# Rotation partners of queries and keys: by transfers within SBUF in place of a second projection

### What does this kernel compute?

```python
def _rotate_half(x):
    x1, x2 = jnp.split(x, 2, axis=-1)
    return jnp.concatenate([-x2, x1], axis=-1)
...
q = (x @ wq).reshape(B, S, HEADS, HEAD_DIM).transpose(0, 2, 1, 3)
k = (x @ wk).reshape(B, S, HEADS, HEAD_DIM).transpose(0, 2, 1, 3)
q = q * cos + _rotate_half(q) * sin
k = k * cos + _rotate_half(k) * sin
```

### What does the change do?

The second weight sets and their setup go. Of q and k only one projection is made; ScalarE copies it from PSUM to SBUF (slots 0 and 2 of `rope`). GpSimd multiplies the copy by the cosine table (`qc`, `kc`). The sync engine issues 8 transfers of 16 partitions for each of q and k, which fetch the row half a head away into slots 1 and 3; VectorE multiplies these in place by a sine table that now carries the sign (`qs`, `ks`), and GpSimd adds (`qa`, `ka`). The order changes with it: the rotary k is projected between the values of the last pair and the scores of the next (a new place 2), and the sums come two pairs later than before. The context load is issued at the start of a job's turn on the sync engine.

```diff
-        ROTARY: (((), ("st",)), ((), ("ap",)), ((), ("xT",)), ((), ("k", "kr", "ap3")))},
+        ROTARY: (((), ("st",)), ((), ("ap",)), ((), ("xT",)), ((), ("ap3",), ("k", "kc")))},
...
-        ROTARY: ((("q",), ("qr",)), ((), ("v",)), ((), ()), ((), ()))},
+        ROTARY: ((("q", "qc"), ()), (("ks", "ka"), ("v",)), (("qs", "qa"), ()), ((), ()))},
...
@@ walk
                 attend(n - 1, SUB - 1)
+            steps(steps_at(n, p, 2))
             if following[0] < N_JOBS:
...
@@ sync
+        def load_partners(n):
+            t, half = TILE_OF[n], ROWS // 2
+            for name, raw, loaded in (("k", 2, k_partner), ("q", 0, q_partner)):
+                u = used(name, n)
+                sp.wait_ge(ring_drained[u.bank], u.drained())
+                for h in range(2):
+                    for g in range(GROUPS):
+                        to, of = ROWS * g + half * h, ROWS * g + half * (1 - h)
+                        sp.dma_start(rope[to:to + half, raw + 1, :], rope[of:of + half, raw, :]).then_inc(loaded, 16)
...
         for n in range(N_JOBS):
+            if n + 3 < N_JOBS and KIND_OF[n + 3] == CROSS and TILE_OF[n + 3] >= 2:
+                load_ctx(TILE_OF[n + 3])
             if n + 2 < N_JOBS:
+                if KIND_OF[n + 2] == ROTARY:
+                    load_partners(n + 2)
                 spread_keys(n + 2)
...
@@ tensor
-                     (CROSS, "k"): w_xqk[0:CE, 1, :], (ROTARY, "q"): w_f[:, 0, :], (ROTARY, "k"): w_f[:, 1, :],
-                     (ROTARY, "qr"): w_f[:, 3, :], (ROTARY, "kr"): w_f[:, 4, :]}[kind, name]
+                     (CROSS, "k"): w_xqk[0:CE, 1, :], (ROTARY, "q"): w_f[:, 0, :], (ROTARY, "k"): w_f[:, 1, :]}[kind, name]
...
@@ scalar
+            elif kind == ROTARY and name in ("q", "k"):
+                ins = nc.scalar.activation(rope[:, 0 if name == "q" else 2, :], ps_g[:], ACT.Copy)
...
@@ vector
+            elif name in ("ks", "qs"):
+                dve.wait_ge(k_partner if name == "ks" else q_partner, 2 * GROUPS * 16 * (t + 1))
+                k = 3 if name == "ks" else 1
+                V.tensor_tensor(by_seq(rope[:, k, :]), by_seq(rope[:, k, :]), table(C_SIN), ALU.mult)\
+                 .then_inc(k_signed if name == "ks" else q_signed, 1)
...
-                    k = ("q", "qr", "k", "kr").index(name)
-                    V.tensor_tensor(by_seq(rope[:, k, :]), by_seq(ps_g[:]), table(C_SIN if k % 2 else C_COS), ALU.mult)\
-                     .then_inc(drained, 1)
...
@@ gpsimd
-                if name == "kr":
+                if name == "kc":
                     wait(pool, kbd_loaded[r], 16 * SLOTS * (n // 2))
-                    G.tensor_tensor(kS[r][:], rope[:, 2, :], rope[:, 3, :], ALU.add).then_inc(k_rotated, 1)
+                    G.tensor_tensor(by_seq(kS[r][:]), by_seq(rope[:, 2, :]), table(C_COS), ALU.mult).then_inc(k_scaled, 1)
...
+            elif name == "ka":
+                pool.wait_ge(k_scaled, t + 1)
+                pool.wait_ge(k_signed, t + 1)
+                G.tensor_tensor(kS[r][:], kS[r][:], rope[:, 3, :], ALU.add).then_inc(k_rotated, 1)
```

More of the change, by code:

```diff
@@ L63 @@
 BANKS = 4
-C_ID, C_ROT, C_LOW, C_COS, C_SIN, C_MASK, C_IOTA, C_BLK = 0, 128, 256, 384, 448, 512, 640, 648
+C_ID, C_LOW, C_COS, C_SIN, C_MASK, C_IOTA, C_BLK = 0, 128, 256, 320, 384, 512, 520
 C_ROW = C_BLK + BLOCKS
@@ L76 @@
 PIECES = 3 * EXPERTS
-def slot_row(c):
-    h, d = divmod(c, D)
-    return h // SLOTS * ROWS + d * SLOTS + h % SLOTS
 def by_slot(w):
@@ L98, in constants @@
     c[:, C_ID:C_ID + P] = np.eye(P)
[L99 to L105, removed]
     c[:, C_LOW:C_LOW + P] = np.triu(np.ones((P, P)), 1)
@@ L110, in constants @@
     c[:, C_COS:C_COS + SEQ] = np.tile(np.repeat(np.cos(emb).T, SLOTS, axis=0), (GROUPS, 1))
-    c[:, C_SIN:C_SIN + SEQ] = np.tile(np.repeat(np.sin(emb).T, SLOTS, axis=0), (GROUPS, 1))
+    signed = np.sin(emb).T * np.where(np.arange(D) < D // 2, -1.0, 1.0)[:, None]
+    c[:, C_SIN:C_SIN + SEQ] = np.tile(np.repeat(signed, SLOTS, axis=0), (GROUPS, 1))
     q, k = np.arange(P)[:, None] % QUARTER, np.arange(SEQ)[None, :]
@@ L172 @@
 TABLES_A, TABLES_B = ("ta0", "ta1", "ta2"), ("tb0", "tb1", "tb2", "tb3", "tb4")
-SETUP_AT = {(0, 1): ("turn",), (0, 2): ("rotate",)}
+SETUP_AT = {(0, 1): ("turn",)}
 SECOND_AT = {(0, 1): ("xT",), (1, 0): ("k",), (1, 1): ("q",), (2, 0): ("v",)}
@@ L176 @@
 TABLES_AT = {(N_JOBS - 2, SUB - 1): "ta0", (N_JOBS - 1, 0): "ta1"}
-NOT_ON_PE = ("st", "ap", "ap3", "st2", "ap2", "pl", "w1") + CHOICE + MOVES + TABLES_A + TABLES_B
+ROTATION = ("kc", "ks", "ka", "qc", "qs", "qa")
+NOT_ON_PE = ("st", "ap", "ap3", "st2", "ap2", "pl", "w1") + ROTATION + CHOICE + MOVES + TABLES_A + TABLES_B
 def steps_at(n, p, place):
@@ L191, in steps_at @@
         elif 0 <= n + away < N_JOBS and not (away == -2 and n == N_JOBS - 1 and p > 0):
-            for name in STEPS[away][KIND_OF[n + away]][p][place]:
-                yield name, n + away
+            for names in STEPS[away][KIND_OF[n + away]][p][place:place + 1]:
+                for name in names:
+                    yield name, n + away
     if place == 1:
@@ L370, in _build @@
     w_given_f = sb("w_given_f", [P, 2, P])
-    w_turned = sb("w_turned", [P, 2, P])
     w_a = sb("w_a", [P, 4, P])
@@ L375, in _build @@
     w2 = sb("w2", [P, 2, P])
-    w_f = sb("w_f", [P, 6, P])
+    w_f = sb("w_f", [P, 4, P])
     w_r = sb("w_r", [P, EXPERTS])
@@ L506, in _build @@
     b2_added = sem("b2_added")
+    q_partner, k_partner = sem("q_partner"), sem("k_partner")
+    q_scaled, k_scaled = sem("q_scaled"), sem("k_scaled")
+    q_signed, k_signed = sem("q_signed"), sem("k_signed")
     q_rotated = sem("q_rotated")
@@ L549, in in_turn, with table, by_seq @@
         dve.wait_ge(dve_chain, chain[0])
+    def table(c):
+        return const[:, c:c + SEQ].unsqueeze(1).broadcast_to([P, 2 * SUB, SEQ])
+    def by_seq(ap):
+        return ap.rearrange("p (b q) -> p b q", q=SEQ)
     numbers = const[:, C_IOTA:C_IOTA + EXPERTS].unsqueeze(1).broadcast_to([P, SUB, EXPERTS])
@@ L981, in _ @@
         loads = [(w_given_f[:, 0, :], a["L0_ffn_wq"]), (w_given_f[:, 1, :], a["L0_ffn_wk"]),
-                 (w_f[:, 2, :], a["L0_ffn_wv"]), (w_f[:, 5, :], a["L0_ffn_wo"])]
+                 (w_f[:, 2, :], a["L0_ffn_wv"]), (w_f[:, 3, :], a["L0_ffn_wo"])]
         loads += [(cols[:, 5:6], column("L0_ffn_g1")), (cols[:, 6:7], column("L0_ffn_g2"))]
@@ L1046, in _ @@
                     load_piece(m)
-            if n + 3 < N_JOBS and KIND_OF[n + 3] == CROSS and TILE_OF[n + 3] >= 2:
-                load_ctx(TILE_OF[n + 3])
         experts_sp(sp)
@@ L1101, in use @@
                 pe.wait_ge(const_ready, 1)
-            elif name == "rotate":
-                drained(used("turn", n))
             elif name == "oT":
@@ L1117, in use @@
                 drained(used("cT" if kind == CROSS and name != "q" else "xT", n))
-            if (name, t) == ("kr", 0):
-                drained(used("rotate", 0))
             free(u)
@@ L1125, in use @@
             elif name == "turn":
[L1126 to L1132, removed]
+                last = mm(ps_g[:, 0:2], ident_slots[:], cols[:, 0:2], start=True, stop=True)
             elif name == "oT":
@@ L1137, in use @@
             elif name == "wo":
-                w = w_a[:, 3, :] if kind == SELF else w_f[:, 5, :]
+                w = w_a[:, 3, :] if kind == SELF else w_f[:, 3, :]
                 for s in range(SUB):
@@ L1308, in use @@
                 apply_third(n)
-            elif name in ("turn", "rotate"):
+            elif name == "turn":
                 u = used(name, n)
-                turned = ring[u.bank][:, 0:2 * P].rearrange("p (k c) -> p k c", c=P)
                 act.wait_ge(ring_filled, u.filled())
[L1313 to L1317, removed]
+                nc.scalar.activation(bias_qk[:], ring[u.bank][:, 0:2], ACT.Copy).then_inc(ring_drained[u.bank], 1)
             elif name in ("lg", "rk"):
@@ L1330, in use @@
                       .then_inc(ring_drained[u.bank], 1)
-            if name in MOVES + CHOICE + TABLES_A + TABLES_B or name in ("turn", "rotate", "pl", "w1", "st", "ap", "ap3", "st2", "ap2", "wo", "ff", "lg", "rk", "qr", "kr") or (kind == ROTARY and name in ("q", "k")):
+            if name in MOVES + CHOICE + TABLES_A + TABLES_B + ROTATION or name in ("turn", "pl", "w1", "st", "ap", "ap3", "st2", "ap2", "wo", "ff", "lg", "rk"):
                 return
@@ L1336, in use @@
                 return
-            if name == "k":
+            if kind == ROTARY and name in ("q", "k"):
+                wait(act, q_rotated if name == "q" else k_rotated, TILE_OF[n])
+            elif name == "k":
                 wait(act, kbd_loaded[r], 16 * SLOTS * (n // 2))
@@ L1423, in stats_of @@
             last.then_inc(mv_ready, 1)
[L1425 to L1429, removed]
         def cast_weights():
@@ L1466, in use @@
                 table_b_dve(dve, name)
-            elif name in ("wo", "ff", "qr", "kr") or (kind == ROTARY and name in ("q", "k")):
```

(27 more changed lines are left out.)

### Where does the old version spend its time?

The page is one execution under the profiler, slowest core; times in us unless marked ns, Lnnn a source line. Parts: engine busy times, 40 slices in busy tenths (PEclk is TensorE's granted clock), DMA queues, the critical chain, the costliest instruction groups (busy, mean ns, idle before and its releaser), DMA issues.

```text
span 652.1 us, 29845 instructions
## 1 busy us (share of the span) xinstructions
PE 587.4 (90%) x12373; PEld 459.2 (70%) x12373; DVE 469.3 (72%) x1134; ACT 379.9 (58%) x759; POOL 261.9 (40%) x370
## 2 busy tenths in 40 slices
PE   3889999989999999799998989997799999999990
PEld 1556667666766676566676666756599999999990
DVE  3548888777879778779898898989856673433562
ACT  3345566656665656476756666464467666766750
POOL 6100101010122123244536476574337877754451
PEclk9989999989999998799999999998989999999995
DMA  4132413120100100001011000110123122432445
GB/s 129 57 100 64 117 46 104 31 83 16 36 16 19 32 20 22 20 27 44 25 39 37 15 31 32 36 40 6 45 69 89 58 87 75 111 100 65 136 139 173
DMA packets 45267, 38.98 MB, mean 60 GB/s; under 512 B 11552, under 2 KB 37728, under 8 KB 45136
## 3 DMA queue, kind: packets, MB, share of 16 engines
q1 hardware_dynamic: 36736, 24.22, 12.9%
q0 software_dynamic: 4320, 8.92, 4.2%
q10 hardware_dynamic: 4080, 3.93, 2.0%
HBM read 18.75 MB, written 12.01 MB: 47 GB/s over the span
## 4 chain that ended last, share of the span: by engine, by line
PE 60%; DVE 21%; issue 7%; POOL 6%; DMA 3%; ACT 1%; SPq 1%; POOLq 0%; DVEq 0%; ACTq 0%
PE ps_s L826 12%; PE ring L1205 9%; PE ring L1167 7%; PE ps_s L1193 7%; DVE rmax L1393 7%; PE ring L834 6%; DVE shifted L1397 6%; PE ring L1221 5%; PE ring L1066 3%; PE ps_s L1180 2%; PE ring L1075 2%; POOL moved_dram L1597 2%; PE ring L1147 2%; PE ring L1143 2%; DVE stats L1417 2%
## 5 line engine op out<-in xcount | busy, mean ns | idle before, releaser
L1252 ACT ACTIVATE probsT<-ring 128x512 f32<-128x512 f32 x192 | 104.6, 594 | 137.2 <-PE ring L1205 137.1
L1393 DVE TENSOR_REDUCE rmax<-ps_s 128x16 f32<-128x1024 f32 x96 | 117.2, 1221 | 27.3 <-PE ps_s L1193 26.7
L1397 DVE TENSOR_TENSOR shifted<-ps_s,rmax 128x1024 f32<-128x1024 f32 x96 | 117.6, 1225 | 9.8
L1205 PEld LDWEIGHTS ring<-const,shifted 128*128 128x128 f32 x768 | 85.7, 145 | 42.3 <-issue 41.9
L1205 PE MATMUL ring<-const,shifted 128*128 128x128 f32 x768 | 109.3, 287 | 3.3 <-DVE room L1483 3.2
L1221 PEld LDWEIGHTS ring<-vbd,probsT 128*32 128x32 f32 x6144 | 64.1, 112 | 45.5 <-issue 29.4
L923 DVE TENSOR_TENSOR room<-room,ps_s 128x384 f32<-128x384 f32 x71 | 39.3, 554 | 76.4 <-PE ring L834 59.1
L790 POOL DMA_INDIRECT y_dram<-room x71 | 70.2, 989 | 53.7 <-DVE room L928 40.3
L826 PE MATMUL ps_s<-room 128*128 128x128 f32 x648 | 83.1, 279 | 1.3 <-issue 0.8
L1221 PE MATMUL ring<-vbd,probsT 128*32 128x18 f32 x6144 | 73.3, 188 | 9.2 <-issue 5.5
L826 PEld LDWEIGHTS ps_s<-room 128*128 128x128 f32 x648 | 78.3, 195 | 1.9 <-issue 1.2
(11 more groups left out here) (187 smaller groups left out, 924.2 us busy)
## 6 DMA issues: line engine op xcount, KB each, us to landing
room<-kS SPq DMA_DIRECT2D x96, 64.0 KB
room<-moved_dram SPq DMA_DIRECT2D x71, 65.0 KB, 1.9
room<-y_dram ACTq DMA_DIRECT2D x10, 256.0 KB, 3.2
room<-in_x SPq DMA_DIRECT2D x8, 256.0 KB, 3.9
cin<-in_ctx SPq DMA_DIRECT2D x8, 192.0 KB, 3.3
w_exp<-in_L_ffn_wg SPq DMA_DIRECT2D x8, 192.0 KB, 3.0
w_exp<-in_L_ffn_wu SPq DMA_DIRECT2D x8, 192.0 KB, 3.1
w_exp<-in_L_ffn_wd SPq DMA_DIRECT2D x8, 192.0 KB, 3.3
```

What stands on the lines that cost most here:

```text
L1205: last = nc.tensor.transpose(ring[u.bank][:, k * P:(k + 1) * P], flat[:, c:c + P], ident)
L1252: nc.scalar.activation(probsT[p % 2][:, 4 * g:4 * g + 4, :], ring[u.bank][:].rearrange("p (k c) -> p k c", c=P), ACT.Exp, scale=SCALE)\
L1393: V.reduce_max(rmax[p % 2][:].rearrange("p (g k) -> p g k", g=GROUPS), ps_s, AX.X).then_inc(rmax_ready, 1)
L1397: V.tensor_tensor(shifted[p % 2][:].rearrange("p (g k) s -> p g k s", g=GROUPS), ps_s, rmax[p % 2][:].rearrange("p (g k) -> p g k", g=GROU ...
```

### How fast was the old version?

| what | before |
|---|---|
| median of 3 runs | 654.97 us (647.98 to 658.4) |
| span of the profiled execution | 652.1 us |
| TensorE (PE) busy | 587.4 us, 90% |
| VectorE (DVE) busy | 469.3 us, 72% |
| ScalarE (ACT) busy | 379.9 us, 58% |
| GpSimd (POOL) busy | 261.9 us, 40% |
| chain that ended last | PE 60%, DVE 21%, issue 7%, POOL 6%, DMA 3% |

### What was expected?

It took TensorE and VectorE, in alternation, to bound each rotary pair, and counted the smaller saving, 11 us, less about 1 us of waits: 655 - 10 = 645 us, range 634 to 656 us.

### Faster or slower?

Run time went up by 1.3%.

The changed kernel takes 658.62 us (median of 4 runs, 657.09 to 660.12) against 651.48 us before (4 runs, 646.96 to 658.40): 1.0129 times the time before, 95% interval 1.0083 to 1.0175. It is slower, by less than 2%.

The account below looks back on a forecast made before the run.

Parts of the forecast that it names:

- The work removed: Rotary jobs: half the projections, 15.2 us of TensorE, and two of four table multiplications per tile, 11.0 us of VectorE.
- reading as no slower: VectorE's remaining table multiplications, 0.686 us each, read SBUF instead of PSUM and were taken to be no slower.
- counting the smaller of the two savings as time: Rotary pairs: of TensorE's 15.2 us and VectorE's 11.0 us saved, the smaller, 11 us, was counted as time gained.
- about 1 us for waits that the longer route leaves: About 1 us subtracted from the saving for waits along copy, transfer, multiplication, sum and spread.
- The reading under it: From about 200 to 450 us, slices read 9 for TensorE and 8 to 9 for VectorE, at full granted clock.
- Most of the transfers' latency does hide: Partner transfers of rotary jobs: most of their latency should hide, the keys' sum coming two pairs before the first scores.
- about one pair, 5 us: Time the partner transfers have between ScalarE's copy and the multiplication that needs them: about one pair, 5 us.
- The strongest way to the other side: GpSimd delivers keys, queries or statistics late, stalling each of 8 jobs by 3 us: 669 us; slower by over 2% 0.09.

### Why was the prediction wrong?

The prediction said 645 us, a gain of 10 us out of 655, with 634 to 656 as the range. The kernel took 658.62 us, 1.3% more than before. As a change the miss is larger than the times say: about 8 us lost (1.0129) where 10 were to be gained, as the 655 us it counted from, the median of three runs, lay above the later medians of the kernel before (648.37 to 651.48 us).

- **The work removed was sized nearly rightly for VectorE and too high for TensorE.** It expected TensorE to lose 15.2 us of projections and VectorE 11.0 us of products. In the profiles TensorE's busy time fell by 10.4 us and VectorE's by 9.6 us. The projections' busy time went from 30.4 to 18.3 us and not to 15.2, as some of the remaining ones ran at half clock. A sine product out of SBUF took 0.685 us against 0.686 out of PSUM, so that reading as no slower was right.

- **The step that failed: counting the smaller of the two savings as time, less "about 1 us for waits that the longer route leaves".** It took two busy engines for a bound, and a saving on both for a saving of the end. The reading under it was too smooth: of the 16.3 us slices from 200 to 440 us that it called 9 for TensorE and 8 to 9 for VectorE at full clock, one for TensorE reads 7 (261 to 277 us, with the clock at 7 too) and four for VectorE read 7. What the traces showed was a chain from pair to pair (scores, maximum, shift, next scores), and work saves time there only if it stood on that chain. The removed second projections stood behind the transposes. In a preparation of a rotary job without those waits (during job 15, counted from 0), the steps in us between successive shifts of VectorE, worked out from the timelines, were as below. The last two columns are the kernels in which only the keys, or only the queries, went by transfers.

| step ending at | before | after | difference | keys' half alone | queries' half alone |
|---|---|---|---|---|---|
| job 15, pair 0 | 4.85 | 5.93 | +1.08 | 5.91 | 4.86 |
| job 15, pair 1 | 4.89 | 3.41 | -1.48 | 3.55 | 4.89 |
| job 15, pair 2 | 4.79 | 4.78 | -0.01 | 5.46 | 4.19 |
| job 15, pair 3 | 4.91 | 5.76 | +0.85 | 4.91 | 5.52 |
| job 16, pair 0 | 3.81 | 4.95 | +1.14 | 3.81 | 4.93 |

  Only pair 1 gains, and the five steps together lose 1.58 us, even here. Pair 0 pays for the keys' projection, which now goes ahead of its scores. Pair 3 pays for the queries' sine product, which now falls on the VectorE of the pair that also has an output projection to add and its statistics to take. The first pair of job 16 pays for GpSimd's sum: the scores waited 1.22 us for it, as GpSimd made row statistics and a 1.28 us addition first. The last two columns bear out which half each cost belongs to: with the keys projected twice again pair 0 is back at 4.86, and with the queries projected twice again pair 3 and the first pair of job 16 are back at 4.91 and 3.81. That it is the product in the one and the sum in the other is read from the traces and was not undone alone.

- **The waits were about 1 us in all by the prediction; three of them alone were 6.7 us.** This is the main cause of the loss. In three jobs the keys' projection stood ahead of the next scores and waited 1.98, 2.26 and 2.51 us for ScalarE's copy of its input, which was queued behind the scaling of another job's rows. VectorE waited with it (2.88, 3.83 and 3.23 us). Half clock came near all three, as one wait began and about 1 us after the other two had ended, and at the second (mean 0.52 over 4 us) the projection took 2.08 in place of 1.02 us; what of it is due to the waits was not separated. With only that copy moved ahead of the scaling, the kernel took 652.29 us, 1.0044 times the kernel before on the same chip in place of 1.0129, so about two thirds of the loss went with these waits. With the queries' half of the change alone, which leaves the keys' projection where it was, it took 651.51 us (1.0023); with the keys' half alone, 662.81 us (1.0169).

- **Most of the transfers' latency does hide, as predicted, but at a price that was not counted.** Without any transfers the kernel took 657.81 us (1.0109), hardly less, and the waits of VectorE that went with them were 4.3 us in all. But they hide only because the keys' projection was moved up: with it put back behind the transposes and the transfers kept, the kernel took 670.17 us (1.0276), and VectorE waited 20.5 us for them over the whole span. The prediction gave the transfer "about one pair, 5 us". The sync engine alone needed 10.6 to 12.7 us to issue the 16 of one job, of it 5.0 to 6.2 us for the keys' 8, before the last of them could land. At the first rotary job the 16 issues stand back to back from 190.27 to 202.00 us. The Trainium skill, "Perfetto Trace Analysis", section "What 'DMA-bound' means", counts an issuing engine whose track is solid with DMA slices as a limit of its own. The trace shows such a track in this stretch, though the kernel as a whole was not bound by it, as it took 657.81 us without the transfers.

- **The strongest way to the other side, GpSimd delivering late, was not the main cause.** With GpSimd's 20 us of cosine products left out the kernel took 662.18 us (1.0184), no better, and the three waits were there as before (7.3 us). Waits of the scores on GpSimd's sum were 2.8 us in all in the changed kernel, three times. GpSimd does stand behind the three waits, as ScalarE's scaling waited for its factors (1.89 us at one of them); but from VectorE's statistics to these factors it took 3.1 us before and 3.4 us after at that place, so it was hardly later, and moving the copy out from behind the scaling was enough.

What stays open: why the kernel with the three waits removed is still not faster than before. Losses like those in the steps above (1.58 us there, and 0.98 us over the same five steps two jobs later) are the likely account, but no run took them away together. Nor was separated how much the smaller setup gives; by the first shift of job 9 (180.1 us before, 172.7 us after) the profiled run of after was 7.4 us ahead, part of it a stretch of half clock that fell there in the profiled run of before.

### What carries over to other kernels?

Moving a step ahead in an engine's order makes all its inputs due earlier: for each of them, look up in the trace how long before use it was ready, and what stands ahead of its producer in that engine's queue, in every job and not only in the typical one. Here the margin was 0.6 us (copy ready at 389.79, used at 390.40 us), and the step moved up by the 2.65 us between the end of the values (387.75 us) and its old place. And where engines hand a chain to each other, count a saving only where the removed work stood on the chain, and price a transfer by its issue time as well as by its landing.

### What did the runs show of the hardware?

- The granted clock fell to half at 384.15 us, 0.03 us into a wait of TensorE of 2.26 us and behind waits of 0.74 and 1.11 us, and stayed there until 390.98 us, so that the work behind the wait ran at half clock too (a projection of 2.08 us in place of 1.02 us, scores of 1.16 us in place of 0.69 us). At two other places it fell 0.8 and 1.0 us after waits of 1.98 and 2.51 us had ended. So the place of a fall does not by itself name the wait that brought it.
- A transfer of 32 KB within SBUF over 16 partitions took the sync engine as long to issue (0.589 us, median of 128) as one of 64 KB over 32 partitions (0.594 us, median of 96): a split into more transfers was paid by the piece.
